# A fused attention and expert layer on eight cores: the gate per token, the attention rows turned two steps later, an early third x tile, key joins in two parts

## The chip, the cores and the metric

One Trainium2 chip. The kernel runs on all 8 cores at once, one of the 8 batch rows on each, with no exchange between cores. The metric is the device time in microseconds of the slowest core, as the median of several runs.

## The reference, cut to what matters

For each batch row `x` [2048 tokens, 1024 features]:

```python
xn = layernorm(x)
q, k, v = split(xn @ w_qkv.T + b_qkv)          # 16 heads of 64
q = silu(q); k = softmax(k, over tokens)
kv = k.T @ v                                    # per head, 64 x 64
out = layernorm(q @ kv) * ln_g + ln_b
gate = sigmoid((xn @ w_g1.T + b_g1) @ w_g2.T + b_g2)
attn = (out * gate) @ w_out.T + b_out
logits = xn @ Wr.T; top 2 of 8 experts, weights by softmax
ffn = sum over the 2 of weight * (xn @ We[e])   # an expert takes at most 769... C rows per batch of 2 x T
return x + attn + ffn
```

(`C = int(Tt*K/Ee*1.5) + 1`, which is 769 for the 2048 tokens of a batch row, the kernel's `CAP`.) The sigmoid is computed as 0.5 + 0.5 tanh(x/2); the factor 0.5 is put into gamma and beta once (L798, L799), so the gated row is `(tanh + 1) * (row * gamma + beta)`.

## The kernel before, in words

Every engine has a program of its own, written out by hand, and all order between them is by semaphores (`wait_ge`, `then_inc`). An engine runs its program in order, so whatever stands behind a wait waits too. `NT` = 16 token tiles of 128 rows, `KC` = 8 feature blocks of 128, `KU` = 32 key units, `NSTEP` = 20 steps of the loop, `NTILE` = 39 tiles of expert rows.

**Rows in.** SyncE requests x tiles 0 and 1, waits for the first half of V's weights (`ld_wv[0]`, issued by GpSimd at L282), and requests tiles 2 to 7 (L235, L245 to L249). For each tile VectorE takes mean and variance (L528 to L531), ScalarE the root (L390), VectorE the reciprocal and -mean/sd (L509, L514), ScalarE writes the normalised rows (L395), TensorE turns them in 8 blocks (L859) and VectorE copies them to `xT` (L519). TensorE starts on V (L872) with tiles 0 to 7 of the first half of the features, then the same tiles' second half, then tiles 8 to 15. GpSimd's next weight load (L303) waits for tile 5.

**Keys, in 32 units `u` (feature block f = u // 4, token quarter c = u % 4).** TensorE: 8 matmuls (L888) into one of 3 banks, then it turns the exponentials of unit u-2 (L897) and multiplies those of u-3 with V (L907), with the router's matmuls (L916) up to u = 12. VectorE: a maximum (L776) per unit, after which ScalarE takes the exponential (L425). Every fourth unit the four quarters are joined: `join_a` (L737, L740) forms the common maximum, ScalarE its exponentials (L430), and `join_b` forms the four scales (L744 to L750) and then, in five more instructions (L754 to L764), adds the four partial products from PSUM into `kv_sb`. The routing (`route()`, L547 to L730: top 2, positions, tables) is a generator whose pieces VectorE runs one a unit from u = 13, where u % 4 is not 3, and the rest in the first four steps of the loop. TensorE turns the logits at u = 15 (L924) and counts positions at u = 23 (L928 to L933). The table that says which token sits in which expert row comes from 32 matmuls of 156 columns (L1052) at step 3.

**The loop, steps `s` (tile i = s - 4).** Per step TensorE runs: a query unit of 8 matmuls (L968; from s = 16 on half of an expert tile, L984), attention of tile i from `q` and `kv_sb` (8 matmuls, L998) into banks 4 and 5, from s = 15 the turning of gathered rows (`turn_rows`, L949), the first half of the gate (L957), a second query unit or expert half, every fourth step the g1 product (L1039), the turning of tile i-1's attention rows (`turn_z`, L1011) and the second half of the gate. VectorE: statistics of the attention rows (L803, L804), the aggregate (L809), from s = 15 a copy of turned gathered rows (L813), then for tile i-1 the gated product `xT = (gt + 1) * turned rows` (L817, one operand in PSUM), then gamma and beta on tile i (L823, L826). GpSimd: weight requests for the experts (L230), then eps, power -0.5 and -mean*rstd in three instructions (L331, L333, L335) on one column each, from s = 12 a gather of expert rows (L345). ScalarE: evictions of the query units with SiLU (L443), tanh of the gate halves (L467, L487), and the normalisation of banks 4 and 5 into `nb` (L472, two instructions). Attention of tile i+1 waits for that normalisation (`n_a`), since it writes the same banks. The gate is computed with the features on the partitions: 4 matmuls of 128 columns for each half.

**Experts.** From n = 5 on TensorE turns tile n+1 of the gathered rows and multiplies tile n with its expert's weights (L984 for the first 8, L1073 for the others); ScalarE evicts with the token's weight (L454), SyncE writes to `eo_d`, GpSimd gathers the next rows (L351).

**Out.** 256 matmuls with `w_out` (L1098); GpSimd gathers each token's two expert rows (L375, L378), VectorE adds them (L833) and x (L839), then adds the projection from PSUM (L848) and the rows are stored.

## Time and profile before

| | us |
|---|---|
| median of 3 runs | 558.05 |
| lowest, highest | 555.39, 559.28 |
| the profiled execution's own time | 558.33 |
| its span on the slowest core (core 7) | 556.6 |
| spans of the 8 cores | 551.0 to 556.6 |

The time is what the runs are compared by; the span runs from the first to the last instruction of one core in the profiled execution. A line of the timeline reads: start, duration, engine, line of the kernel, operation, output, inputs, count, and in brackets the idle time of the engine just before and what ended it.

### The profile page before, as it was taken

The numbers are of one execution on the slowest core, as the hardware profiler recorded it, in microseconds if no ns is written. First come the engines' busy times: TensorE is split into PE (matmuls) and PEld (weight loads), VectorE is DVE, ScalarE is ACT, GpSimd is POOL, SyncE is SP. The second block draws the span as 40 slices with busy tenths as digits, with TensorE's granted clock in tenths as the row PEclk, the third lists the DMA queues.
The fourth block names the chain that finished last, engine by engine and source line by source line (L and its number), as shares of the span: only waits on it lengthen the run. The fifth ranks groups of instructions, "written<-read, shape, count | busy, mean of one in ns | idle before, by whom it ended". The sixth has DMA issues, their size and how long they took to land.

```text
span 556.6 us, 9650 instructions; the slowest of 8 cores (551.0 to 556.6 us)
## 1 busy us (share of the span) xinstructions
PE 476.9 (86%) x2916; PEld 234.7 (42%) x2916; DVE 251.0 (45%) x498; ACT 202.4 (36%) x350; POOL 161.3 (29%) x228
## 2 busy tenths in 40 slices
PE   1489999999897888989888789999999979986994
PEld 1244554445453354445445444444444434432331
DVE  4464631246767665656557611111111101084687
ACT  3265654444454425556545522222222222100000
POOL 3000300007001303334545431142222644363461
PEclk9899999999988889999989999999999998998998
DMA  9799999646996953878897953299435796579997
GB/s 154 228 168 323 244 229 198 183 131 83 154 165 95 142 86 47 111 105 116 114 151 116 203 142 112 95 197 200 132 118 165 203 166 130 165 220 306 339 275 245
DMA packets 43615, 94.00 MB, mean 169 GB/s; under 512 B 6832, under 2 KB 10928, under 8 KB 43568
## 3 DMA queue, kind: packets, MB, share of 16 engines
q0 software_dynamic: 22992, 45.37, 49.9%
q1 hardware_dynamic: 17008, 43.79, 24.0%
q10 hardware_dynamic: 3568, 4.24, 2.3%
q8 instruction: 28, 0.46, 0.4%
q14 instruction: 19, 0.16, 0.1%
HBM read 96.78 MB, written 22.81 MB: 215 GB/s over the span
## 4 chain that ended last, share of the span: by engine, by line
PE 49%; DVE 14%; issue 14%; DMA 12%; ACT 6%; POOL 3%; DVEq 1%; ACTq 0%; SPq 0%; POOLq 0%
PE ps L1073 16%; PE ps L888 9%; PE ps L872 9%; DMA big<-eo_d,sl_i 5%; PE ps L968 3%; ACT qb L454 3%; DMA big<-x_tm 3%; PE ps L984 2%; DMA qb<-xs_d,tok_i 2%; DMA big<-wv_t 2%; ACT nb L472 2%; PE ps L916 1%; DVE xT L817 1%; DVE st L803 1%; PE ps L907 1%
## 5 line engine op out<-in xcount | busy, mean ns | idle before, releaser
L1073 PE MATMUL ps<-wk,xgt 128*128 x496 | 113.3, 382 | 7.2 <-ACT qb L454 5.5
L454 ACT ACTIVATE qb<-ps,wsl 128x512 bf16<-128x512 f32 x78 | 53.6, 688 | 115.5 <-PE ps L1073 99.4
L829 DVE COPY xgt<-pb 128x1024 bf16<-128x1024 bf16 x33 | 22.8, 691 | 129.7 <-PE pb L949 125.8
L1073 PEld LDWEIGHTS ps<-wk,xgt 128*128 128x128 bf16 x496 | 48.5, 98 | 62.5 <-issue 13.8
L1098 PE MATMUL ps<-big,xT 128*128 128x512 bf16 x256 | 60.4, 388 | 4.9 <-DVE big L848 4.9
L872 PE MATMUL ps<-big,xT 128*128 128x512 bf16 x256 | 61.0, 394 | 2.4 <-DMA big<-wv_t 2.3
L888 PE MATMUL ps<-xT,big 128*128 128x512 bf16 x256 | 62.8, 391 | 0.0
L968 PE MATMUL ps<-xT,big 128*128 128x512 bf16 x256 | 60.7, 384 | 0.0
L351 POOL DMA_INDIRECT qb<-xs_d,tok_i x31 | 30.2, 974 | 70.3 <-PE pb L949 68.4
L230 POOL DMA_DIRECT2D wk<-we x64 | 35.4, 591 | 43.9 <-PE ps L888 40.8
L1098 PEld LDWEIGHTS ps<-big,xT 128*128 128x128 bf16 x256 | 23.9, 99 | 36.9 <-issue 12.2
L872 PEld LDWEIGHTS ps<-big,xT 128*128 128x128 bf16 x256 | 25.1, 101 | 31.3 <-issue 6.0
L472 ACT ACTIVATE nb<-ps,rs 128x512 bf16<-128x512 f32 x32 | 23.1, 773 | 41.5 <-POOL rs L335 41.5
L888 PEld LDWEIGHTS ps<-xT,big 128*128 128x128 bf16 x256 | 24.0, 100 | 31.2 <-issue 9.1
L968 PEld LDWEIGHTS ps<-xT,big 128*128 128x128 bf16 x256 | 24.2, 99 | 25.4 <-issue 1.8
L984 PE MATMUL ps<-wk,xgt 128*128 128x512 bf16 x128 | 31.1, 391 | 2.3 <-ACT qb L443 2.3
L949 PE MATMUL pb<-ident_b,qb 128*128 128x128 bf16 x312 | 23.8, 219 | 10.5 <-DMA qb<-xs_d,tok_i 3.2
L776 DVE TENSOR_REDUCE nmx<-ps 128x1 f32<-128x512 f32 x32 | 21.9, 690 | 23.3 <-PE ps L888 21.6
L425 ACT ACTIVATE big<-ps,nmx 128x512 bf16<-128x512 f32 x32 | 22.0, 687 | 27.3 <-DVE nmx L776 27.2
L949 PEld LDWEIGHTS pb<-ident_b,qb 128*128 128x128 bf16 x312 | 18.2, 97 | 26.0 <-issue 25.9
L859 PE MATMUL pb<-ident_b,qb 128*128 128x128 bf16 x128 | 11.4, 241 | 19.3 <-ACT qb L395 19.3
L375 POOL DMA_INDIRECT big<-eo_d,sl_i x16 | 15.3, 958 | 40.2 <-DVE big L839 18.4
(184 smaller groups left out, 581.2 us busy)
## 6 DMA issues: line engine op xcount, KB each, us to landing
big<-x_tm SPq DMA_DIRECT2D x32, 512.0 KB, 10.2
wk<-we POOLq DMA_DIRECT2D x64, 256.0 KB, 10.3
eo_d<-qb SPq DMA_DIRECT2D x39, 256.0 KB
big<-x_fm SPq DMA_DIRECT2D x8, 1024.0 KB, 10.2
xs_d<-qb SPq DMA_DIRECT2D x16, 256.0 KB, 11.5
y<-big SPq DMA_DIRECT2D x16, 256.0 KB
y<-big ACTq DMA_DIRECT2D x16, 256.0 KB
big<-wk_t POOLq DMA_DIRECT2D x2, 1024.0 KB, 29.2
```

The costliest lines, as they stand in the source:

```text
L230: g.dma_start(out=wk8[k][:, 1024 * e:1024 * (e + 1)], in_=we[e][128 * k:128 * (k + 1), :]).then_inc(ld_w[e], 16)
L351: g.indirect_dma_start(out=qb[:, n % 4, :], out_offset=None, in_=xs_d, in_offset=bass.IndirectOffsetOnAxis(ap=tok_i[:, ORDER[n]:ORDER[n] + ...
L454: a.activation(qb[:, 4 + n % 4, 512 * h:512 * (h + 1)], bank(expert_bank(2 * n + h)), AF.Copy, scale=wsl[:, ORDER[n]:ORDER[n] + 1]).then_i ...
L472: m = a.activation(nb[:, i % 2, 512 * h:512 * (h + 1)], bank(4 + h), AF.Identity, bias=rs2[:, i % 2, 3:4], scale=rs2[:, i % 2, 1:2])
L829: v.tensor_copy(xgt[:, m % 2, :], bank_t(6 + m % 2)).then_inc(tg_v, 1)
L872: i = t.matmul(bank(n % 4), xT[:, k, 128 * x:128 * (x + 1)], wstrip(2, h)[:, k, :], start=(k == 0), stop=(k == KC - 1))
L888: i = t.matmul(bank(u % 3), big[:, k, 3072 + 128 * f:3072 + 128 * (f + 1)], xT[:, k, 512 * c:512 * (c + 1)], start=(k == 0), stop=(k == KC ...
L949: i = t.transpose(bank_t(6 if n <= 4 else 6 + n % 2)[:, 128 * k:128 * (k + 1)], qb[:, n % 4, 128 * k:128 * (k + 1)], ident_b[:])
L968: m = t.matmul(bank(n % 3), big[:, k, 7168 + 128 * f:7168 + 128 * (f + 1)], xT[:, k, 512 * c:512 * (c + 1)], start=(k == 0), stop=(k == KC ...
L984: m = t.matmul(bank(expert_bank(2 * n + h)), xgt[:, n % 2, 128 * k:128 * (k + 1)], wk8[k][:, 1024 * b + 512 * h:1024 * b + 512 * (h + 1)], ...
L1073: m = t.matmul(bank(expert_bank(2 * n + h)), xgt[:, n % 2, 128 * k:128 * (k + 1)], wk8[k][:, bass.ds(at, 512)], start=(k == 0), stop=(k == ...
L1098: m = t.matmul(bank((m2 + 4) % 8), xT[:, k, 128 * x:128 * (x + 1)], big[:, k, 512 * h:512 * (h + 1)], start=(k == 0 and x < 8), stop=(k == ...
```

## The change

- SyncE requests x tile 2 together with 0 and 1, ahead of the wait for V's weights.
- `join_b` keeps the scales; the five instructions that add the partial products are a new `join_c`, run one unit later (u % 4 = 0), after that unit's maximum. Routing pieces now run at the units where u % 4 is not 0; TensorE turns the logits at u = 14 and ScalarE's exponential of the routing comes at u = 21. The loop over u is one unit longer.
- The gate is computed with the tokens on the partitions: one matmul of 512 columns for each half (`g1` is the stationary operand).
- VectorE applies gamma and beta to tile i-1 in step i, then copies tile i-2's turned rows from PSUM to `xT` (`xz_v`), then multiplies tile i-1's rows with `gt + 1`, all in SBUF (`z_v`).
- TensorE turns tile i-2 in step i; the loops of TensorE and VectorE are one step longer, and the waits on `z_v` that protected `xT` or bank 6 are now on `xz_v`.

```diff
-            load_x(0)
-            load_x(1)
+            for t in range(3):
+                load_x(t)
             s.wait_ge(ld_wv[0], 16)
-            for t in range(2, 8):
+            for t in range(3, 8):
...
-                if u == 23:
+                if u == 21:
                     a.wait_ge(w0_v, 1)
...
                 v.tensor_scalar(cb[:, 20:24], cb[:, 8:12], cb[:, 17:18], None, op0=ALU.mult).then_inc(dd, 1)
+
+            def join_c(f, n):
+                kb = bank(4 + f % 2)
                 v.wait_ge(kv_pe, 4 * f + 4)
-                v.wait_ge(dd, n + 4)
-                kb = bank(4 + f % 2)
+                v.wait_ge(dd, n)
...
-            for u in range(KU + 4):
+            for u in range(KU + 5):
...
                     join_b((u - 7) // 4, n)
-                    n += 7
+                    n += 4
+                if u >= 8 and u % 4 == 0:
+                    join_c((u - 8) // 4, n)
+                    n += 3
...
-                if 13 <= u < KU and u % 4 != 3:
+                if 13 <= u < KU and u % 4 != 0:
                     next(routing, None)
 
-            for s in range(NSTEP + 1):
+            for s in range(NSTEP + 2):
...
-                if 15 <= s <= NSTEP:
+                if s >= 15:
                     turned = s - 15
                     v.wait_ge(tg_pe, turned + 1)
-                    v.tensor_copy(xgt[:, turned % 2, :], bank_t(6 if turned <= 4 else 7)).then_inc(tg_v, 1)
-                if i >= 1:
-                    v.wait_ge(tz_pe, i)
-                    v.wait_ge(ga_a, 2 * i)
-                    v.scalar_tensor_tensor(
-                        xT[:, :, 128 * (i - 1):128 * i], gt[:, (i - 1) % 2, :].rearrange("p (c n) -> p c n", c=KC),
-                        1.0, bank_t(6).rearrange("p (c n) -> p c n", c=KC),
-                        op0=ALU.add, op1=ALU.mult).then_inc(z_v, 1)
-                if 0 <= i < NT:
-                    v.wait_ge(n_a, i + 1)
-                    v.tensor_tensor(nb[:, i % 2, :], nb[:, i % 2, :], g_rep[:], ALU.mult).then_inc(dd, 1)
+                    v.tensor_copy(xgt[:, turned % 2, :], bank_t(7 if turned == 5 else 6)).then_inc(tg_v, 1)
+                if 1 <= i <= NT:
+                    v.wait_ge(n_a, i)
+                    v.tensor_tensor(nb[:, (i - 1) % 2, :], nb[:, (i - 1) % 2, :], g_rep[:], ALU.mult).then_inc(dd, 1)
                     n += 1
                     v.wait_ge(dd, n)
-                    v.tensor_tensor(nb[:, i % 2, :], nb[:, i % 2, :], b_rep[:], ALU.add).then_inc(n_v, 1)
-            for m in range(6, NTILE):
+                    v.tensor_tensor(nb[:, (i - 1) % 2, :], nb[:, (i - 1) % 2, :], b_rep[:], ALU.add).then_inc(dd, 1)
+                    n += 1
+                if i >= 2:
+                    v.wait_ge(tz_pe, i - 1)
+                    v.tensor_copy(xT[:, :, 128 * (i - 2):128 * (i - 1)],
+                                  bank_t(6).rearrange("p (c n) -> p c n", c=KC)).then_inc(xz_v, 1)
+                if 1 <= i <= NT:
+                    v.wait_ge(dd, n)
+                    v.wait_ge(ga_a, 2 * i)
+                    v.scalar_tensor_tensor(nb[:, (i - 1) % 2, :], gt[:, (i - 1) % 2, :], 1.0,
+                                           nb[:, (i - 1) % 2, :], op0=ALU.add, op1=ALU.mult).then_inc(z_v, 1)
+            for m in range(7, NTILE):
...
-                if u == 15:
+                if u == 14:
                     t.wait_ge(lg_v, 1)
...
                 if n <= 4:
-                    t.wait_ge(z_v, 10 + n)
+                    t.wait_ge(xz_v, 9 + n)
...
                 if n == 6:
-                    t.wait_ge(z_v, NT)
+                    t.wait_ge(xz_v, NT - 1)
+                if n == 8:
+                    t.wait_ge(xz_v, NT)
...
-                for f in range(4 * h, 4 * h + 4):
-                    m = t.matmul(bank((7, 3)[h])[:, 128 * (f % 4):128 * (f % 4 + 1)], wg2_sb[:, 128 * f:128 * (f + 1)],
-                                 g1_sb[:, (i // 4) % 2, 128 * (i % 4):128 * (i % 4 + 1)], start=True, stop=True)
+                m = t.matmul(bank((7, 3)[h]), g1_sb[:, (i // 4) % 2, 128 * (i % 4):128 * (i % 4 + 1)],
+                             wg2_sb[:, 512 * h:512 * (h + 1)], start=True, stop=True)
...
             def turn_z(i):
-                t.wait_ge(n_v, i + 1)
+                t.wait_ge(z_v, i + 1)
                 if i >= 1:
-                    t.wait_ge(z_v, i)
+                    t.wait_ge(xz_v, i)
                 else:
                     t.wait_ge(route_v, 1)
-                if i >= 10:
-                    t.wait_ge(tg_v, min(i - 9, 5))
+                if i >= 9:
+                    t.wait_ge(tg_v, min(i - 8, 7) if i != 14 else 5)
...
-            for s in range(NSTEP + 1):
+            for s in range(NSTEP + 2):
...
-                if i >= 1:
-                    turn_z(i - 1)
+                if i >= 2:
+                    turn_z(i - 2)
...
-            for n in range(5, NTILE):
+            for n in range(6, NTILE):
```

## Rows read from the trace of the kernel before

**Rows 1.** The page: its head, and the chain that ended last by engine

```profile
span 556.6 us, 9650 instructions; the slowest of 8 cores (551.0 to 556.6 us)
...
PE 49%; DVE 14%; issue 14%; DMA 12%; ACT 6%; POOL 3%; DVEq 1%; ACTq 0%; SPq 0%; POOLq 0%
```

**Rows 2.** Windows: busy us of PE, PEld, DVE, ACT, POOL; PEclk, DMA share, GB/s

```profile
138.70:203.70 65.00, 54.92 (x348) 27.66 (x347) 48.12 (x138) 29.44 (x65) 6.38 (x12) 0.92 0.94 138
203.70:285.30 81.60, 69.19 (x537) 40.22 (x538) 48.17 (x77) 44.63 (x75) 34.09 (x70) 0.98 0.70 95
```

**Rows 3.** Timeline of the first 42 us: tiles 2 to 7 arrive

```profile
20.43 0.69 DVE L528 BATCH_NORM_STATS2 st<-big 128x6 f32<-128x512 f32 x1 [8.27 <-DMA big<-x_tm]
...
23.59 0.68 DVE L528 BATCH_NORM_STATS2 st<-big 128x6 f32<-128x512 f32 x1
...
25.59 0.92 POOL L303 DMA_DIRECT2D big<-wv_t  x1 [18.70 <-DMA big<-x_tm]
...
30.00 0.69 DVE L519 COPY xT<-pb 128x1024 bf16<-128x1024 bf16 x1 [0.63 <-PE pb L859]
...
41.12 0.61 PE L859 MATMUL pb<-ident_b,qb 128*128 128x128 bf16 x8 [0.64 <-ACT qb L395]
```

**Rows 4.** Timeline of the key stage and the table behind it

```profile
152.10 0.38 PE L897 MATMUL pb<-ident_b,big 128*128 128x128 bf16 x4 [2.19 <-ACT big L425]
...
152.78 3.49 PE L888 MATMUL ps<-xT,big 128*128 128x512 bf16 x8
...
192.59 0.81 DVE L706 TENSOR_TENSOR rf<-iota_b,hbf 128x624 bf16<-128x624 bf16 x1 [0.45 <-DVE hbf L694]
...
203.70 3.96 PE L1052 MATMUL ps<-big,qb 128*128 128x156 bf16 x32 [2.18 <-DVE big L717]
```

**Rows 5.** Timeline: attention of tile 0 and of tile 11

```profile
209.23 0.61 PE L998 MATMUL ps<-kv_sb,qb 128*128 128x128 bf16 x8
...
278.80 0.61 PE L998 MATMUL ps<-kv_sb,qb 128*128 128x128 bf16 x8
```

**Rows 6.** Timeline of one step of the loop, tile 14

```profile
300.98 0.69 DVE L823 TENSOR_TENSOR nb<-nb,g_rep 128x1024 bf16<-128x1024 bf16 x1 [0.54 <-issue]
...
301.78 0.69 DVE L826 TENSOR_TENSOR nb<-nb,b_rep 128x1024 bf16<-128x1024 bf16 x1
...
302.39 0.69 DVE L803 BATCH_NORM_STATS2 st<-ps 128x6 f32<-128x512 f32 x1
...
303.85 0.21 DVE L809 BATCH_NORM_AGGREGATE mv<-st 128x2 f32<-128x12 f32 x1 [0.17 <-DVE st L804]
...
304.23 0.23 POOL L331 TENSOR_SCALAR rs<-mv 128x1 f32<-128x1 f32 x1 [2.25 <-DVE mv L809]
304.61 0.57 POOL L333 TENSOR_TENSOR rs<-rs,mhalf 128x1 f32<-128x1 f32 x1
...
305.35 0.26 POOL L335 TENSOR_SCALAR rs<-mv,rs 128x1 f32<-128x1 f32 x1 [0.18 <-POOL rs L333]
...
305.57 1.22 DVE L817 SCALAR_TENSOR_TENSOR xT<-gt,pb 128x1024 bf16<-128x1024 bf16 x1 [0.93 <-PE pb L1011]
305.76 1.45 ACT L472 ACTIVATE nb<-ps,rs 128x512 bf16<-128x512 f32 x2 [2.71 <-POOL rs L335]
```

**Rows 7.** The chain that ended last: start, duration, what (the g1 product)

```profile
248.93 1.84 PE ps L1039 x8
```

**Rows 8.** Timeline near the end: gather issues beside additions on VectorE

```profile
493.89 1.22 DVE L839 TENSOR_TENSOR big<-big 128x1024 f32<-128x1024 f32 x1
...
494.28 1.66 POOL L378 DMA_INDIRECT big<-eo_d,sl_i  x1 [0.27 <-issue]
...
538.49 0.95 POOL L378 DMA_INDIRECT big<-eo_d,sl_i  x1 [0.27 <-issue]
```

**Rows 9.** Timeline: tile 12's step, and the loop's end

```profile
285.30 3.19 PE L984 MATMUL ps<-wk,xgt 128*128 128x512 bf16 x8 [2.33 <-ACT qb L443]
...
319.08 0.61 PE L949 MATMUL pb<-ident_b,qb 128*128 128x128 bf16 x8 [1.54 <-DVE xT L817]
```

More of the change, by code:

```diff
@@ L157, in build_nc @@
                                                sem("ga_pe"), sem("ga_a"))
-        at_pe, at_v, at_g, n_v, n_a = sem("at_pe"), sem("at_v"), sem("at_g"), sem("n_v"), sem("n_a")
-        tz_pe, z_v, pp = sem("tz_pe"), sem("z_v"), sem("pp")
+        at_pe, at_v, at_g, n_a = sem("at_pe"), sem("at_v"), sem("at_g"), sem("n_a")
+        z_v, tz_pe, xz_v, pp = sem("z_v"), sem("tz_pe"), sem("xz_v"), sem("pp")
         ld_g = [sem(f"ld_g{i}") for i in range(4)]
@@ L750, in join_b @@
                 v.tensor_scalar(cb[:, 20:24], cb[:, 8:12], cb[:, 17:18], None, op0=ALU.mult).then_inc(dd, 1)
+            def join_c(f, n):
+                kb = bank(4 + f % 2)
                 v.wait_ge(kv_pe, 4 * f + 4)
-                v.wait_ge(dd, n + 4)
-                kb = bank(4 + f % 2)
+                v.wait_ge(dd, n)
                 v.scalar_tensor_tensor(acc[:, 0, :], kb[:, 0:128], cb[:, 20:21], bv_rep[:, 128 * f:128 * (f + 1)],
                                        op0=ALU.mult, op1=ALU.add).then_inc(dd, 1)
-                v.wait_ge(dd, n + 5)
+                v.wait_ge(dd, n + 1)
                 v.scalar_tensor_tensor(acc[:, 1, :], kb[:, 128:256], cb[:, 21:22], acc[:, 0, :],
                                        op0=ALU.mult, op1=ALU.add).then_inc(dd, 1)
-                v.wait_ge(dd, n + 6)
+                v.wait_ge(dd, n + 2)
                 v.scalar_tensor_tensor(acc[:, 0, :], kb[:, 256:384], cb[:, 22:23], acc[:, 1, :],
                                        op0=ALU.mult, op1=ALU.add).then_inc(dd, 1)
-                v.wait_ge(dd, n + 7)
+                v.wait_ge(dd, n + 3)
                 for s in (slice(0, 64), slice(64, 128)):
@@ L1024, in tensor_program @@
                     attention(i)
-                if 15 <= s <= NSTEP:
+                if s >= 15:
                     turn_rows(s - 15)
@@ L1085, in tensor_program @@
                     t.wait_ge(ld_wo, 64)
-                    t.wait_ge(z_v, NT)
+                    t.wait_ge(xz_v, NT)
                     t.wait_ge(n_a, NT)
```

## The prediction

> **What bounds the kernel now.** I read the page first (the span and the chain that ended last), then the stages in a table of windows, then the timeline inside each stage that the change touches. The profiled execution took 558.33 us with a span of 556.6, so 1.7 lie outside; the median of three runs is 558.05, and the two agree. No engine is full: TensorE holds 49% of the chain, VectorE 14% and bare issue 14% [rows 1]. Of the stages, the end of the key stage with the routing (138.7 to 203.7) shows VectorE busy 48.1 of 65.0 us in many short dependent instructions, and the token loop up to its 12th tile (203.7 to 285.3) shows TensorE busy 69.2 of 81.6 [rows 2]. Everything behind the loop (the experts from 319 on, then the gather of their rows) waits for TensorE's order or for transfers started from it; it moves as a block, so what the first 319 us win or lose arrives at the end.
>
> **Part 1, x tile 2 requested at once.** VectorE starts tile 2 at 20.43 and tile 3 at 23.59, 3.15 a tile; from tile 3's start to the turning of tile 7 at 41.12 pass 17.5 us, 0.7 of it a wait for a slow TensorE (0.63 idle at 30.00) [rows 3]. From 41.12 on TensorE has a backlog and runs without a gap to the keys. With tile 2 early, the chain starts with tile 3 as soon as that lands. Tile 2 landed at 20.4 and tile 5 at 25.6 (GpSimd's wait) [rows 3], 1.7 a tile, so tile 3 came at about 22.1 (an estimate). Its request now goes out later, behind a wv_t load that shares the engines with tile 2, but the bytes ahead of it are the same. Tile 7 is turned at 22.1 + 16.8 = 38.9: 2.2 won. Bounds: a full tile (3.2) and the 0.7 more; nothing, or 1 lost, if wv_t comes late. The weights for V and the keys keep some slack, so I let it through. I take -2.2.
>
> **Part 2, key joins in two parts, routing a unit earlier.** The instructions are the same; VectorE is the engine that ends this stage, so moving them gives only its waits. Today a join keeps the next maximum back; TensorE then sits 2.19 idle at 152.10 and its next unit of eight matmuls takes 3.49 instead of 1.9, for which VectorE itself waits later. Split, the maximum comes about 0.7 earlier; about 1.0 of VectorE's wait goes, and so does the 0.45 ahead of the first table comparison at 192.59: 1.4. The table matmuls started at 203.70 after 2.18 idle and took 3.96 for 32 of 156 columns, 0.124 each, which is the 1.2 GHz level; at 2.4 GHz it would be about half [rows 4]. They now start at 202.3 after an idle time of about 0.8 (TensorE arrived at 201.5 and is not earlier, since the table load of ScalarE stands behind the last join's exponential). I count half of the 1.8: 0.9. Sum -2.3; bounds 0 and -4.
>
> **Part 3, the loop.** Attention starts at 209.23 for tile 0 and at 278.80 for tile 11: 69.6 for 11 steps, 6.32 each [rows 5]. A step is a circle: when ScalarE has normalised a tile, VectorE multiplies it by gamma and adds beta (0.69 each, starting 0.80 apart), and only then takes the statistics of the next tile; the aggregate, three GpSimd instructions and ScalarE's pair close it, from 300.98 to 307.21 in the step shown [rows 6]. The change takes gamma and beta of this tile out of the circle. What is left, from the aggregate's start: 1.91 to the ScalarE pair, 1.45 for it, 0.14 + 0.61 attention, 0.09, and 1.46 for the statistics: 5.67. TensorE needs (69.19 - 3.96 - 3 x 1.84) / 12 = 5.0 in a plain step [rows 2, 4, 7], so it does not bound there; in the three steps with the g1 product of 1.84 it needs about 6.75. VectorE has 1.67 + 0.8 + 0.7 + a copy of 0.69 + the product of 1.22 = 5.1. Gate by token costs nothing: one matmul of 512 columns for four of 128, the same columns. By this alone the loop to tile 11 takes 3 x 6.75 + 8 x 5.67 + 0.5 = 66.1, 3.5 less.
>
> But look at what stands beside GpSimd's three instructions. Today it is the product at 305.57 or a copy, each with one operand in PSUM, and the three take 0.23, 0.57 and 0.26 in all 16 steps, the spread under 0.02 [rows 6]. After the change it is gamma, beta and the new product, each with **both inputs in SBUF**. Near the end of the run a GpSimd gather issue that reads its indices takes 0.95 alone, but 1.66 when it starts at 494.28 inside a VectorE add of two SBUF operands that ends at 495.11; it ends 0.83 after that add, as if it had been held until then [rows 8]. Nine more gather issues behind it end 0.81 to 0.83 after such an add, in bf16 and in f32. So I let each GpSimd instruction wait for the VectorE instruction that got there first. From the aggregate's start: gamma 0.12 to 0.81, so the first GpSimd instruction ends at about 0.95; beta 0.92 to 1.61, so the second ends at 2.07; the third is ready at 2.25, but the product (beta + 0.61 + 0.61) started at 2.14 and runs to 3.36; it ends at about 3.5, and ScalarE starts at 3.68 instead of 1.91. A plain step becomes 7.43. Bounds for the place: 5.67 (nothing held) and 7.43.
>
> The Trainium skill's page "SBUF — State Buffer", section "Who interferes with whom", says that a VectorE instruction with two SBUF inputs contends with a GpSimd one that reads SBUF, and that the loser is blocked for the whole instruction. By that rule all three instructions are held, as above; by the rows alone only gather issues are shown to be, and that reading's sum is the first rival's, 546.6, and the rule's is 560.2.
>
> At 7.43 TensorE idles 2.4 in a plain step. Idle times of 2.19, 2.18 and 2.33 were each followed by matmuls at half rate (eight in 3.19 at 285.30), one of 1.54 was not [rows 4, 9]. So a slowed step follows: attention 0.4 later, the turn late, so that the product no longer stands ahead of the third GpSimd instruction; such a step comes to 6.9. Tile by tile: 5.7 (nothing to gate yet), 7.0, 8.7 (g1, slowed), 7.45, 7.4, 6.9, 6.75, 7.45, 7.4, 6.9, 6.75 = 78.4, 8.8 more than 69.6. The third instruction misses by 0.1 to 0.2 only and will win now and then; I take +7.5, bounds -3.5 and +13.
>
> **Part 4, from tile 11 to the experts.** The wait for the last query rows (2.33 at 285.30 [rows 9]) stays, about 0.3 longer. With tiles 12 to 15 the copy of gathered rows stands between the aggregate and gamma; only the second and third instructions are held, by 0.6: 6.25 a step against 6.32. Sum 0. At the end the turning of rows no longer waits 1.54 for the last product [rows 9], and 0.4 comes back through a later tanh: -1.1. Bounds -3.7 and +0.5 together. The new semaphore waits of TensorE (the turned copy, later turns) are met by then; queued behind them are an expert's half and its eviction, with most of a step to spare. GpSimd's weight and gather requests sit behind its three instructions and move with them; the weights have slack.
>
> **Sum.** -2.2 - 2.3 + 7.5 + 0 - 1.1 = +1.9: 558.33 + 1.9 = 560.2 us. By the median it would be 559.9; I keep 560.2.
>
> **Rivals.** (a) *Nothing is held*: small instructions of one column slip through. Loop -3.5, tiles 11 to 15 -2.0, tail -1.7, with parts 1 and 2 -11.7: 546.6. For it: no row shows these three forms held. Against it: the ten gather issues. (b) *The third instruction gets in ahead of the product*: ScalarE starts at 2.66, a plain step 6.4, the loop 71.8 (+2.2), in all -3.4: 554.9. For it the narrow margin; against it that the gap of 0.18 ahead of the third is in every step. (c) *The other side: TensorE's clock.* If the idle time of the plain steps lets it fall ahead of every g1 step, each of the three takes 8.7; the loop is 82.3 (+12.7), and of part 2 the clock's share goes: -2.2 - 1.4 + 12.7 - 1.1 = +8.0: 566.3. It decides as soon as plain steps idle over some 2 us in a row; the place is tiles 1 to 10. (d) That x tile 2 only delays wv_t: costs the 2.2, inside the range.
>
> **How the numbers follow.** Chances: forecast 0.52, (a) 0.12, (b) 0.20, (c) 0.16. The forecast's own spread is about 3 either way from the loop and 2 from parts 1 and 2. A measurement here can tell about 1% from no change, 552.5 to 563.6. Faster: (a) 0.12, a third of (b) 0.06, 0.01 of the rest: 0.19. Slower: most of (c) 0.14 and an edge of the forecast 0.06: 0.20. Same: 0.61. The range leaves out (a) and the far edge of (c): 549.5 to 567.
>
> **What would show it.** Right: GpSimd's three instructions longer than 0.23, 0.57 and 0.26, their ends just behind VectorE's; ScalarE starting about 3.6 behind the aggregate in plain steps; attention starts 7 and more apart; matmul groups at half rate in the loop; tile 3's statistics near 22; the table matmuls under 3.5 long. Wrong: the three at today's lengths and steps of 5.7, which gives 547; or a tile 3 as late as now; or TensorE's first table matmul still behind 203.

## The result, and the profile after

The change makes the kernel 0.56% slower: 561.28 us, median of 9 runs (558.70 to 562.54), against 558.04, median of 9 (555.39 to 569.54); ratio 1.0056 [1.0034, 1.0079]. The profiled execution took 562.36 with a span of 560.7. The prediction was 560.2. The 569.54 is one execution in a slower state of the chip, which the ratios leave out. Beside the kernels built later the kernel before took 554.1 to 554.7 as a median, so kernels are compared by their ratio to it, not by microseconds.

The page of the changed kernel, head and chain by engine. It hardly differs from [rows 1]:

```profile
span 560.7 us, 9492 instructions; the slowest of 8 cores (547.0 to 560.7 us)
...
PE 48%; issue 15%; DVE 13%; DMA 11%; ACT 6%; POOL 5%; DVEq 1%; ACTq 0%; SPq 0%; POOLq 0%
```

The windows that answer to [rows 2], of the same lengths: 65 us up to the table's matmuls, and 81.6 behind them, which here end 3.7 ahead of tile 11's attention (us, busy of PE, PEld, DVE, ACT, POOL; clock, DMA share, GB/s):

```profile
132.41:197.41 65.00, 55.61 (x362) 27.72 (x360) 49.21 (x143) 28.94 (x65) 7.60 (x15) 0.95 0.91 137
197.41:279.01 81.60, 67.44 (x400) 33.87 (x401) 46.42 (x76) 38.76 (x65) 39.80 (x59) 0.90 0.49 84
```

The table's matmuls start 6.3 earlier. In the loop GpSimd is busy 39.8 instead of 34.1, and TensorE's mean clock is 0.90 instead of 0.98. Both stand behind the time that the loop takes. The timeline of the changed kernel, the places of [rows 3 to 5] and [rows 9]:

```profile
17.66 3.57 PE L880 MATMUL ps<-big,xT 128*128 128x512 bf16 x8 [3.52 <-DMA big<-wv_t]
19.08 0.69 DVE L528 BATCH_NORM_STATS2 st<-big 128x6 f32<-128x512 f32 x1 [3.54 <-DMA big<-x_tm]
36.46 0.61 PE L867 MATMUL pb<-ident_b,qb 128*128 128x128 bf16 x8 [0.64 <-ACT qb L395]
...
197.41 2.35 PE L1061 MATMUL ps<-big,qb 128*128 128x156 bf16 x32 [0.39 <-DVE big L717]
...
201.32 0.61 PE L1007 MATMUL ps<-kv_sb,qb 128*128 128x128 bf16 x8
...
282.72 0.61 PE L1007 MATMUL ps<-kv_sb,qb 128*128 128x128 bf16 x8
...
289.54 3.38 PE L993 MATMUL ps<-wk,xgt 128*128 128x512 bf16 x8 [2.88 <-ACT qb L443]
```

Tile 3 starts at 19.08, not 23.59. The table's 32 matmuls take 2.35 instead of 3.96. The attention of tile 0 is 7.9 earlier, and that of tile 11 is 3.9 later: the loop takes 81.4 instead of 69.6. At 289.54 the wait for the last query rows is 2.88 instead of 2.33, and the eight matmuls behind it take 3.38 where they took 3.19 [rows 9].

One plain step of the changed loop (timeline), against [rows 6]:

```profile
238.91 0.21 DVE L814 BATCH_NORM_AGGREGATE mv<-st 128x2 f32<-128x12 f32 x1 [0.17 <-DVE st L809]
239.03 0.67 DVE L821 TENSOR_TENSOR nb<-nb,g_rep 128x1024 bf16<-128x1024 bf16 x1
239.29 0.50 POOL L331 TENSOR_SCALAR rs<-mv 128x1 f32<-128x1 f32 x1 [3.07 <-DVE mv L814]
239.80 0.69 DVE L824 TENSOR_TENSOR nb<-nb,b_rep 128x1024 bf16<-128x1024 bf16 x1
239.93 1.00 POOL L333 TENSOR_TENSOR rs<-rs,mhalf 128x1 f32<-128x1 f32 x1
240.41 0.68 DVE L828 COPY xT<-pb 128x1024 bf16<-128x1024 bf16 x1
241.01 1.21 DVE L833 SCALAR_TENSOR_TENSOR nb<-gt,nb 128x1024 bf16<-128x1024 bf16 x1
241.10 1.25 POOL L335 TENSOR_SCALAR rs<-mv,rs 128x1 f32<-128x1 f32 x1 [0.18 <-POOL rs L333]
242.51 1.45 ACT L472 ACTIVATE nb<-ps,rs 128x512 bf16<-128x512 f32 x2 [3.89 <-POOL rs L335]
244.10 0.61 PE L1007 MATMUL ps<-kv_sb,qb 128*128 128x128 bf16 x8 [2.42 <-ACT nb L472]
```

GpSimd's one-column instructions last 0.50, 1.00 and 1.25 instead of 0.23, 0.57 and 0.26. Read each end beside VectorE's: gamma ends at 239.70 and L331 at 239.79; beta at 240.49 and L333 at 240.93; the product at 242.22 and L335 at 242.35. The copy at 240.41, whose source is in PSUM, holds nothing: L333 ends 0.44 behind beta, as it does behind a multiplication with no copy after it (hold_two_inputs below). ScalarE starts 3.60 behind the aggregate, not 1.91. What follows in the next step, with the g1 product:

```profile
244.76 3.57 PE L977 MATMUL ps<-xT,big 128*128 128x512 bf16 x8
...
248.26 1.91 PE L1048 MATMUL ps<-xT,wg_sb 128*64 128x512 bf16 x8
...
250.11 0.62 PE L1020 MATMUL pb<-ident_b,nb 128*128 128x128 bf16 x8
...
250.83 1.45 ACT L472 ACTIVATE nb<-ps,rs 128x512 bf16<-128x512 f32 x2 [4.75 <-PE pb L1020]
```

After 2.42 idle the q unit takes 3.57 instead of 1.89; the g1 product and the turn stand behind it in TensorE's order, and ScalarE waits for the turn (nb has two buffers). That step takes 8.41, at a mean granted clock of 0.80; the plain step ahead of it took 7.38 at 1.00.

**Reading all eight cores.** The time is that of the slowest core, and its stages are not typical. So each profile is read here as means over its cores: the start of attention of tile 0; from there to tile 11; from 11 to 15; from 15 to the end of the span. The ratio is that of the timed runs. What each kernel is stands in the next section.

```
kernel                              tile 0  0 to 11  11 to 15  rest    ratio to before
before                              208.25  69.59    28.36     247.08
after                               202.39  80.55    28.18     244.53  1.0056 [1.0034, 1.0079]
loop_only                           205.58  78.87    27.49     243.51  1.0132 [1.0092, 1.0171]
x_tile_alone                        203.34  69.59    28.18     245.41  0.9944 [0.9924, 0.9964]
parts12                             201.95  69.59    27.45     245.44  0.9897 [0.9866, 0.9929]
vector_waits                        201.84  70.36    29.15     243.68  0.9939 [0.9918, 0.9960]
copy_first                          201.67  74.52    29.34     242.70  1.0002 [0.9980, 1.0025]
turn_early_copy_first               201.61  71.94    26.90     244.17  0.9927 [0.9901, 0.9953]
turn_early_copy_first_query_first   201.63  71.39    25.23     244.83  0.9858 [0.9827, 0.9889]
all_free                            201.91  71.04    25.23     244.36  0.9902 [0.9878, 0.9927]
held_turn_and_query_first           201.72  81.18    25.09     243.17  1.0027 [1.0008, 1.0047]
hold_two_inputs                     207.18  74.22    28.42     244.05  1.0068 [1.0029, 1.0106]
hold_one_input                      205.91  69.29    28.33     246.17  0.9994 [0.9970, 1.0017]
parts12_query_first                 201.48  69.59    25.24     246.03  0.9841 [0.9816, 0.9865]
```

The rest differs between cores of one profile by more than most effects here: 238.8 to 249.8 in the changed kernel. On core 7 it was 249.2, and 249.3 in the kernel before.

### The profile page after: what moved, and what is told of

Same layout as the page of the kernel before. It is cut to its first block, busy times and chain, and to the rows that moved or that the text cites. A ratio compares the mean times of both kernels' runs of the same rounds, so it can differ in the third digit from the quotient of the medians.

```text
span 560.7 us, 9492 instructions; the slowest of 8 cores (547.0 to 560.7 us)
## 1 busy us (share of the span) xinstructions
PE 480.2 (86%) x2820; PEld 230.0 (41%) x2820; DVE 259.4 (46%) x514; ACT 202.7 (36%) x350; POOL 177.0 (32%) x228
## 4 chain that ended last, share of the span: by engine, by line
PE 48%; issue 15%; DVE 13%; DMA 11%; ACT 6%; POOL 5%; DVEq 1%; ACTq 0%; SPq 0%; POOLq 0%
PE ps L1082 16%; PE ps L880 9%; PE ps L977 5%; PE ps L896 5%; DMA big<-eo_d,sl_i 5%; PE ps L993 4%; ACT qb L454 3%; DMA big<-wv_t 3%; DMA qb<-xs_d,tok_i 2%; PE ps L1007 2%; PE ps L924 1%; POOL rs L333 1%; DMA big<-x_tm 1%; ACT nb L472 1%; POOL rs L335 1%
## 5 line engine op out<-in xcount | busy, mean ns | idle before, releaser
L837 DVE COPY xgt<-pb 128x1024 bf16<-128x1024 bf16 x32 | 22.1, 691 | 126.0 <-PE pb L959 122.1
L977 PE MATMUL ps<-xT,big 128*128 128x512 bf16 x256 | 68.5, 420 | 0.0
L896 PE MATMUL ps<-xT,big 128*128 128x512 bf16 x256 | 60.2, 379 | 0.0
L977 PEld LDWEIGHTS ps<-xT,big 128*128 128x128 bf16 x256 | 26.9, 106 | 33.1 <-issue 10.5
L896 PEld LDWEIGHTS ps<-xT,big 128*128 128x128 bf16 x256 | 23.4, 98 | 29.9 <-issue 6.7
L778 DVE TENSOR_REDUCE nmx<-ps 128x1 f32<-128x512 f32 x32 | 22.1, 691 | 23.3 <-PE ps L896 21.3
L959 PE MATMUL pb<-ident_b,qb 128*128 128x128 bf16 x312 | 23.7, 218 | 10.2 <-DMA qb<-xs_d,tok_i 4.0
L331 POOL TENSOR_SCALAR rs<-mv 128x1 f32<-128x1 f32 x16 | 6.4, 400 | 65.6 <-DVE mv L814 65.6
```

Of the source, the lines that this page charges most:

```text
L778: v.tensor_reduce(nmx[:, u:u + 1], bank(u % 3), AX.X, ALU.max, negate=True).then_inc(mx_v, 1)
L896: i = t.matmul(bank(u % 3), big[:, k, 3072 + 128 * f:3072 + 128 * (f + 1)], xT[:, k, 512 * c:512 * (c + 1)], start=(k == 0), stop=(k == KC ...
L959: i = t.transpose(bank_t(6 if n <= 4 else 6 + n % 2)[:, 128 * k:128 * (k + 1)], qb[:, n % 4, 128 * k:128 * (k + 1)], ident_b[:])
L977: m = t.matmul(bank(n % 3), big[:, k, 7168 + 128 * f:7168 + 128 * (f + 1)], xT[:, k, 512 * c:512 * (c + 1)], start=(k == 0), stop=(k == KC ...
```

## Experiments

**The parts one by one.** First the loop's part alone: the diff without the edits to x tile 2 (SyncE's requests) and to the key joins and the routing.

> The kernel before with the loop's part of the change alone. Theory (the three held GpSimd instructions and the slowed steps behind them make the loop from tile 0 to tile 11 last 81.4 us instead of 69.6): the time is before + 11.8 = 569.8, the loop 81 to 82, and the attention of tile 0 stays at 209.2. Rival (part of the longer loop comes from its earlier start, in which weights or rows are not there yet): the loop takes under 79 and the time is under 567.

Measured: ratio 1.0132; the loop 78.9 as a mean, 78.0 to 81.2 by core. GpSimd's three have means of 0.40, 0.97 and 0.57 over the 16 steps, as in the changed kernel. So the loop's part is the loss. The numbers came out on the rival's side (78.87 as a mean, a time of 560.25), but not for its reason: core 6 starts at 203.2, as early as cores of the changed kernel, and its loop takes 78.1, while core 0 starts at 206.0 and takes 81.2. What differs is how many of the three steps with a g1 product take 8.4 and not 6.73: 12 of 24 over the cores here, 20 of 24 in the changed kernel, 1.65 each. Between 209 and 272 us the mean granted clock is 0.92 to 0.95 by core here, 0.89 to 0.92 there and 1.00 in the kernel before; why it falls less often here stays open. By the ratio the loss is 7.3 us, 4.5 under the expected 11.8: at the mean of the cores the loop costs 9.3, not core 7's 11.8, and a stage behind it is shorter (the last static expert matmul starts 21.9 behind the last of tile 15's attention, 23.45 before).

Then x tile 2 alone:

```
-            load_x(0)
-            load_x(1)
+            for t in range(3):
+                load_x(t)
             s.wait_ge(ld_wv[0], 16)
-            for t in range(2, 8):
+            for t in range(3, 8):
```

> The kernel before with x tile 2 requested at once, nothing else. Theory (the chain of statistics starts with tile 3 as soon as it lands, and all behind moves as a block): the mean over the cores of the first key matmul falls from 89.3 to 90.7 in the four profiles with the old start to 87.1, attention of tile 0 from 206.7 to about 204, the time to 2.7 under before, 551.7 (0.995). Rival (the keys' weights or the routing give it back): the keys start at 87.1 but attention of tile 0 stays over 205.5.

Measured: the first key matmul at 87.0, attention of tile 0 at 203.3, ratio 0.9944. All as expected.

And both parts ahead of the loop, with the old loop:

> The kernel before with x tile 2 early and the key joins in two parts, the loop as before. Theory (both parts are true gains, and the loop is a block of 69.6): attention of tile 0 at 201.3, its loop 69.6, the time 558.0 - 7.9 = 550.1. Rival (what these parts win, the old loop or the transfers behind it give back): attention of tile 0 at 201.3 but the time at 553 or more.

Measured: ratio 0.9897, 5.7 won; attention of tile 0 at 201.95; the loop 69.59, the same as before to a hundredth. The key stage is 84.3 long here, 85.9 in x_tile_alone, and the table's matmuls take 2.35 instead of 2.9 as a mean. By the ratios the x tile gives 3.1 of the 5.7 and keys and table 2.6. By the stages: from the first key matmul to attention of tile 0 pass 114.6 to 114.7 in all nine kernels with the split joins, and 116.4 to 117.6 in the five without. That the time fell by 5.7 and not 7.9 is mostly the choice of cores: 7.9 was core 7 against core 7. The four profiles with neither part have tile 0 at 205.6 to 208.3, x_tile_alone at 203.3, and the nine with both at 201.5 to 202.4.

**Does VectorE hold GpSimd, and which instructions do it?** Two kernels put VectorE instructions into the old loop, beside GpSimd's three; they change nothing that is computed:

```
                     v.bn_aggr(mv2[:, i % 2, :], st2[:, i % 2, :]).then_inc(at_v, 1)
+                    if i < 11:
+                        for j in range(2):
+                            v.tensor_tensor(xgt[:, j, :], g_rep[:], b_rep[:], ALU.mult)
...
```

> The kernel before, with two more VectorE instructions behind each aggregate of tiles 0 to 10: gamma times beta, 128x1024 bf16, both in SBUF, into a buffer that nobody reads yet (0.69 each). Theory (two SBUF inputs hold GpSimd): L331 ends 0.1 behind the first (0.5 long instead of 0.23), L333 0.44 behind the second (1.0 instead of 0.57), L335 stays at 0.26 or waits for the next one; ScalarE starts 0.7 later. Rival (GpSimd's lengths in the changed kernel come from something else there, such as its own weight requests): 0.23, 0.57 and 0.26 in all tiles.

and, in place of the last line, `v.tensor_reduce(acc[:, j, 0:1], g_rep[:], AX.X, ALU.max)`:

> The kernel before, with two more VectorE instructions behind each aggregate of tiles 0 to 10 that read one operand in SBUF: the maximum over gamma's 1024 columns, into an unused column. Theory (only two SBUF inputs hold GpSimd): 0.23, 0.57 and 0.26 stay, although VectorE is busy reading SBUF all the while (0.7 to 1.2 each). Rival (any busy VectorE reading SBUF holds it): lengths as in the run with two inputs or longer.

Timeline of hold_two_inputs, one step on core 0:

```profile
238.61 1.24 DVE L812 TENSOR_TENSOR xgt<-g_rep,b_rep 128x1024 bf16<-128x1024 bf16 x2
238.87 0.47 POOL L331 TENSOR_SCALAR rs<-mv 128x1 f32<-128x1 f32 x1 [3.61 <-DVE mv L809]
239.48 0.80 POOL L333 TENSOR_TENSOR rs<-rs,mhalf 128x1 f32<-128x1 f32 x1
...
240.46 0.26 POOL L335 TENSOR_SCALAR rs<-mv,rs 128x1 f32<-128x1 f32 x1 [0.18 <-POOL rs L333]
240.87 1.45 ACT L472 ACTIVATE nb<-ps,rs 128x512 bf16<-128x512 f32 x2 [3.04 <-POOL rs L335]
```

and of hold_one_input, core 3:

```profile
239.91 2.29 DVE L812 TENSOR_REDUCE acc<-g_rep 128x1 f32<-128x1024 bf16 x2
240.16 0.23 POOL L331 TENSOR_SCALAR rs<-mv 128x1 f32<-128x1 f32 x1 [3.62 <-DVE mv L809]
240.55 0.57 POOL L333 TENSOR_TENSOR rs<-rs,mhalf 128x1 f32<-128x1 f32 x1
241.29 0.26 POOL L335 TENSOR_SCALAR rs<-mv,rs 128x1 f32<-128x1 f32 x1 [0.18 <-POOL rs L333]
```

The two multiplications (1.24 together, issued 0.6 apart) hold L331 to 0.47 and L333 to 0.80, which ends 0.43 behind them; the loop grows by 4.6. The two reductions keep VectorE busy on SBUF for 2.29, all through GpSimd's chain, and the three keep 0.23, 0.57 and 0.26; the loop is 69.3. So a VectorE that is busy reading SBUF is not enough. A reduction is another kind of instruction, though. That it is the second SBUF operand and not the kind shows in the product, which in the kernel before has one operand in PSUM (timeline, core 7):

```profile
243.22 1.22 DVE L817 SCALAR_TENSOR_TENSOR xT<-gt,pb 128x1024 bf16<-128x1024 bf16 x1 [0.15 <-PE pb L1011]
243.24 0.23 POOL L331 TENSOR_SCALAR rs<-mv 128x1 f32<-128x1 f32 x1 [3.62 <-DVE mv L809]
243.62 0.57 POOL L333 TENSOR_TENSOR rs<-rs,mhalf 128x1 f32<-128x1 f32 x1
```

The first two keep 0.23 and 0.57 all inside it, while beside the same instruction with both operands in SBUF (L833 of the changed kernel) L335 takes 1.25. My 1.0 for L333 was 0.2 too much, as the instructions overlap.

**Take the hold away in the changed kernel.** In two ways. First only by a wait:

```
+                if 0 <= i < NT:
+                    v.wait_ge(at_g, i + 1)
                 if 1 <= i <= NT:
                     v.wait_ge(n_a, i)
                     v.tensor_tensor(nb[:, (i - 1) % 2, :], nb[:, (i - 1) % 2, :], g_rep[:], ALU.mult)...
...
```

> The changed kernel with one wait added: VectorE starts gamma only when GpSimd's third instruction has ended. Theory (held GpSimd): the three take 0.23, 0.57 and 0.26 again, ScalarE starts 1.9 behind the aggregate, a plain step is bound by VectorE at about 6.5 (1.9 of waiting, 3.2 of the four instructions, 1.46 of statistics), the loop about 73, the time 553. Rival (VectorE's own amount of work or TensorE's order bounds the step): the added wait costs its 1.9 in each of 16 steps, the time 570 or more.

The groups of that run, core 4 (line, instruction, count, busy, mean ns):

```profile
L333 POOL TENSOR_TENSOR rs<-rs,mhalf 128x1 f32<-128x1 f32 x16 | 9.1, 570 | 2.4 <-POOL rs L331 0.2
L335 POOL TENSOR_SCALAR rs<-mv,rs 128x1 f32<-128x1 f32 x16 | 4.2, 262 | 2.8 <-POOL rs L333 2.8
L331 POOL TENSOR_SCALAR rs<-mv 128x1 f32<-128x1 f32 x16 | 3.8, 235 | 66.9 <-DVE mv L814 66.9
```

An added wait of 1.7 per step shortens the loop by 10.2 (80.55 to 70.36), ratio 0.9939. So the held instructions set the changed loop, the lower clock too: with them free no g1 step takes over 6.74, and between 209 and 272 us the granted clock is 1.00 on all eight cores. The other way was VectorE's order: the copy of the turned tile, whose source is PSUM, from behind beta to ahead of gamma.

> The changed kernel with VectorE's copy of the turned tile (its source in PSUM) moved from behind beta to ahead of gamma, nothing else. Theory (an instruction of two SBUF inputs holds GpSimd's three): the three run beside the copy and a gap, take 0.23 to 0.3, 0.57 and 0.26 to 0.4; ScalarE starts 1.9 to 2.1 behind the aggregate; a plain step takes 6.0, the loop to tile 11 about 68.5 instead of 81.4, the time 548. Rival (the longer step comes from TensorE's order, the turn two steps behind): VectorE only waits 0.7 more for the turn, a step is as long or longer, the time 561 to 569.

Measured: 0.25, 0.63 and 0.40 as means on core 6 (so the third is still held in part), but the loop 74.5 and the ratio 1.0002, where 548 would have been 0.982. The timeline of core 6 shows what I had missed:

```profile
221.54 1.45 ACT L472 ACTIVATE nb<-ps,rs 128x512 bf16<-128x512 f32 x2 [4.66 <-PE pb L1020]
221.54 0.69 DVE L821 COPY xT<-pb 128x1024 bf16<-128x1024 bf16 x1 [4.05 <-PE pb L1020]
```

ScalarE and VectorE both wait for the turn, which stands behind the second q unit. So a second limit lies under the first, and the turn two steps behind makes it: the normalisation needs the buffer of the tile two back. Turning it ahead of that q unit:

```
+                if 2 <= i < 11:
+                    turn_z(i - 2)
                 if s < 16:
                     q_unit(2 * s + 1)
...
-                if i >= 2:
+                if i >= 11:
                     turn_z(i - 2)
```

> Copy first, and TensorE turns the tile two steps back right behind the gate's first half instead of behind the step's second q unit (tiles 0 to 8). Theory (in copy_first ScalarE's normalisation and VectorE's copy both waited for that turn, up to 4.6 us, because nb has two buffers; that is the second cause of the 8.4 and 7.1 us steps): no wait of ScalarE on the turn is left, ScalarE starts 1.9 to 2.3 behind the aggregate, a plain step takes 5.7 to 6.0, one with the g1 product 6.75; the loop to tile 11 takes 67 to 69 (74.5 in copy_first, 69.6 in the kernel before), the time 6 under copy_first's 553.75, so 547 to 548. Rival (the slow steps are TensorE's clock alone, and the turn's place is no matter): the loop stays at 73 or more, the time at 552 or more.

Measured: the loop 71.9, ratio 0.9927, 549.77 us, so 3 to 5 of loop more than the theory had and 1 less than the rival. The waits on the turn are gone and the plain steps are 6.2 to 6.3, not 5.7 to 6.0, because the copy now comes at once and gamma reaches L333. Timeline of core 0:

```profile
218.49 0.68 DVE L825 TENSOR_TENSOR nb<-nb,g_rep 128x1024 bf16<-128x1024 bf16 x1
218.55 1.06 POOL L333 TENSOR_TENSOR rs<-rs,mhalf 128x1 f32<-128x1 f32 x1
```

**The third wait beside it.** ScalarE evicts the last query rows of a block behind a normalisation that waits for GpSimd:

```
                     a.activation(gt[:, i % 2, 0:512], bank(7), AF.Tanh, scale=0.5).then_inc(ga_a, 1)
+                    if s < 16 and p == 3:
+                        q_evict(2 * s + 1)
                     a.wait_ge(at_g, i + 1)
...
```

(The eviction's old place behind the normalisation is skipped in these steps.)

> The run above, and in each fourth step ScalarE evicts the last query rows of a block ahead of its wait for the normalisation. Theory (attention of tiles 4, 8 and the expert half ahead of tile 12 wait for that eviction, 2.3 each before and after): 0.5 to 1 is won at tiles 4 and 8 each and 2 at tile 12, in all 3 under the run above. Rival (the eviction only takes the place of the normalisation, which then holds the same attention): within 1 of the run above.

Measured: 0.5 at tiles 4 and 8 each, and the step into tile 12 from 8.0 (9.4 on core 7) to 5.8; ratio 0.9858, 3.8 us under the run above, of which the stages up to tile 15 show 2.2. This is the theory.

To weigh these two waits with the hold left in:

> The changed kernel, GpSimd's instructions still held (VectorE's order untouched), with the turn of the tile two steps back ahead of the second q unit, and the last query rows' eviction ahead of the normalisation. It tells the held instructions apart from the two waits that stand beside them. Theory (the held third instruction sets the plain step at 7.4, and the turn behind a slowed q unit the g1 step at 8.4): the lengths stay 0.5, 1.0 and 0.9 to 1.25; g1 steps fall to about 7.4, those before tiles 4 and 8 from 8.0 to 7.4, the ones at 6.45 rise to 7.4, since the product no longer comes late; the loop is 79 instead of 80.6, the step into tile 12 falls from 10.0 to 7.5, the time is 4 under the changed kernel's, 0.998 of before. Rival (TensorE's lower clock alone makes the g1 steps 8.4): they stay at 8.4, the loop over 80.5.

The groups of that run, core 0:

```profile
L333 POOL TENSOR_TENSOR rs<-rs,mhalf 128x1 f32<-128x1 f32 x16 | 15.5, 970 | 2.4 <-POOL rs L331 0.2
L335 POOL TENSOR_SCALAR rs<-mv,rs 128x1 f32<-128x1 f32 x16 | 14.1, 882 | 2.8 <-POOL rs L333 2.8
```

and the g1 step of core 0 (timeline):

```profile
245.67 1.01 PE L1009 MATMUL ps<-kv_sb,qb 128*128 128x128 bf16 x8 [2.43 <-ACT nb L474]
...
246.90 1.06 PE L1022 MATMUL pb<-ident_b,nb 128*128 128x128 bf16 x8
...
247.75 2.51 PE L979 MATMUL ps<-xT,big 128*128 128x512 bf16 x8
...
250.45 1.26 POOL L335 TENSOR_SCALAR rs<-mv,rs 128x1 f32<-128x1 f32 x1 [0.18 <-POOL rs L333]
```

The loop and the time are the rival's, the g1 steps are divided. With the turn early the third instruction is held in each of tiles 1 to 10 (0.88 as a mean over all 16, 0.57 in the changed kernel). Of the 24 g1 steps 16 take 8.2 to 8.4, all three on core 0, and 8 take the theory's 7.38, all three on core 4. The granted clock tells them apart: 0.80 over core 0's step from 245.67, half for its first 3.3 us, and 1.00 over core 4's first g1 step. So a lower clock makes the 8.4, but the hold alone already takes 7.38, where the changed kernel's g1 step at full clock takes 6.74. The loop is 81.2 (79.1 to 82.3 by core). The steps into tiles 4 and 8 did fall from 8.0 to 7.5, and tile 12's from 8.5 to 10.0 down to 6.4, so the ratio is 1.0027. While the hold is there the early turn wins nothing; and with the hold out (vector_waits) the clock does not fall.

**The best of both.** The hold taken out altogether (gamma waits for at_g behind the early copy):

> The changed kernel with the turn early, the query rows first, the copy first and then a wait of gamma for GpSimd's third instruction. Theory (in the run without that wait L333 is held by gamma, 0.87 instead of 0.57): 0.23, 0.57 and 0.26 in all tiles, ScalarE 1.9 behind the aggregate, a plain step falls from 6.24 to 5.9 to 6.1 (VectorE is then nearly full), the loop to 69.5, the time 1.5 to 2 under that run's, 0.983 of before. Rival (VectorE bounds the step once it waits 0.9 more): steps of 6.3 and over, 0.987 or more.

Measured: 0.23, 0.57 and 0.26, plain steps 5.6 to 6.5 (one of 7.6 on three cores), but the g1 steps rise to 7.64, the loop is 71.0 and the ratio 0.9902. The ratio is the rival's; what makes it is not the plain steps but the g1 steps. Its timeline, core 2:

```profile
239.41 1.22 DVE L837 SCALAR_TENSOR_TENSOR nb<-gt,nb 128x1024 bf16<-128x1024 bf16 x1 [0.17 <-DVE nb L832]
...
240.89 0.61 PE L1024 MATMUL pb<-ident_b,nb 128*128 128x128 bf16 x8 [0.74 <-DVE nb L837]
```

The wait makes the product late, and now the early turn waits for it in front of the q unit and the g1 product. By the stages this kernel and the one without the wait are level (71.04 and 71.39), while the ratios differ by 0.4%, with intervals that touch ([0.9878, 0.9927] and [0.9827, 0.9889]); whether there is a difference stays open.

The old loop with both parts ahead of it, and the query rows first:

> The loop of before with x tile 2 early and the keys in two parts (parts12), and the last query rows' eviction ahead of the normalisation. Theory: the step into tile 12 falls from 8.2 to 9.5 to about 6.5, tiles 0 to 11 stay at 69.6 or win 0.3, the time is 2 under parts12, 0.986 of before, level with the best so far. Rival (the experts' weights are late as soon as tile 12 comes earlier): the step into tile 12 falls but the static experts are longer by as much, 0.990.

Measured: 546.56 us, ratio 0.9841 [0.9816, 0.9865]. Tiles 0 to 11 take 69.59 again, 11 to 15 take 25.24 instead of 27.45, and the static experts end 23.5 behind tile 15's attention as before, so no weight was late. It has the lowest ratio of all, 8.8 us under before, though its interval overlaps that of turn_early_copy_first_query_first. It has nothing of the new loop.

## Why the prediction was right, and where it was not

The time and the sign were right, and so was the mechanism of the loop. That the time came so close is in part luck: the loop's term was 3.5 too small, and the terms ahead of it and behind it won 3.0 more than forecast.

**Part 1** (forecast -2.2): -4.7 on core 7, between 41.12 [rows 3] and 36.46. Over the cores the first key matmul came at 87.0 in x_tile_alone, against 90.7, 89.1, 90.3 and 89.3 in the four profiles with the old start, 89.8 as a mean: -2.8. The step that failed is the landing of tile 3, put at 22.1 by 1.7 a tile; its statistics began at 19.08. The bound (3.9) held the mean, not core 7. The figure over the cores is the safer one: in the profile of the kernel before the first key matmul comes at 88.5 to 92.9 by core.

**Part 2** (forecast -2.3): -1.4 by the starts of tile 0 in x_tile_alone and parts12 (203.3 to 201.95). Measured from the first key matmul, which leaves out how late the keys began, it is 116.8 as a mean of the five kernels with the old joins against 114.7: -2.1. The chain was right: the table's matmuls take 2.35, at full rate. They took 3.8 as a mean over the cores only in the profile shown, and 2.9 to 3.4 in the others with the old keys.

**Part 3** (forecast +7.5): +11.0 over the cores, +11.8 on core 7, inside the bounds. The mechanism was right: held by two SBUF inputs, ends right behind VectorE's, ScalarE 3.60 behind the aggregate where 3.68 was forecast, plain steps of 7.38 where 7.43 was. Shown by vector_waits and the two hold runs, not only argued. By "Who interferes with whom" of the Trainium skill's page "SBUF — State Buffer", the loser is blocked for the whole instruction; the runs agree, and L333's end 0.44 behind the blocker is 0.3 more than that of the other two. The step that failed is the tile-by-tile list: it let one g1 step run at the lower clock (8.7) and two at 6.75. On core 7 all three took 8.4, over the cores 20 of 24, which was rival (c)'s mechanism: +3.0 against the list. The steps into tiles 4 and 8 took 8.0 instead of 7.45, +1.1, because the last query rows are evicted behind the late normalisation; the forecast took that wait up only for tile 12. The other six came out 1.1 shorter, two of them at 6.46 and 6.45, with L335 at 0.26: in them and in the g1 steps the product came too late to hold it. Together +3.0: from the list's 78.4 to the measured 81.4. The other 1.3 I had taken off myself, from 8.8 to 7.5, for a third instruction that would win now and then: the list already had those. One reading of the rows was off without harm: of the nine further gather issues that were held, six stand behind the one at 494.28 and three ahead of it.

**Part 4** (forecast 0 and -1.1): the static experts ended 1.6 earlier behind tile 15's attention (21.9, 23.45), tiles 11 to 15 took -0.2. As forecast, the wait of 1.54 is gone and the tanh comes later: TensorE's wait for it at the loop's end grew from 1.08 to 1.63. A wait of 0.75 for a copy of gathered rows, which the forecast did not name, went too.

Forecast +1.9; by stages over the cores -5.9 + 11.0 - 0.2 - 2.6 = +2.4; by the timed runs +0.56%, 3.1 us. The -5.9 holds more than parts 1 and 2: the four profiles with neither have tile 0 at 206.7 as a mean, the one of the kernel before at 208.25. The rest (-2.6) is 1.6 from part 4 and 1.0 that no step named; it is smaller than its spread over the cores. The gain of the parts that win 1% and the loss of the loop cancel nearly, which is why the result looks like a change that does little.

**Rivals.** (a) fell: L331 was held in tiles 1 to 10, L333 in every tile from 1 on, L335 in about every other one of tiles 1 to 10. (b), the third instruction getting ahead of the product, came true only behind a late turn, in five of the tiles 1 to 10: in the g1 steps, and in two plain steps, which took 6.45, near its 6.4; it did not make the loop 71.8. (c) had the loop nearest (82.3 forecast, 81.4 on core 7, 80.6 over the cores; the forecast's own was 77.1); its 566.3 was too high because the loop was 1.7 shorter over the cores and the start, the table and the static experts won more than its sum had. (d) had its wait: V's first matmul went from 16.25 to 17.66 on core 7, its wait for wv_t from 2.34 to 3.52; it cost less than the early tile won.

## What to carry to other kernels

Ahead of moving work off a circle of dependences, list what will stand beside each short instruction of the other engines: moved VectorE work cost nothing by its own length here, it cost by having two SBUF operands beside three one-column GpSimd instructions. When a stall's cause is removed, look at the same trace for the next wait of the same instruction (the turn, then the clock); three of them stood one behind another here. And split a change that moves little before judging it: parts of -1.0% and +1.3% were inside this one, and an eviction moved by a few lines gave the old loop another half per cent (0.9897 to 0.9841).

## What was not expected of the hardware

GpSimd's `pow` (L333) ended 0.42 to 0.45 behind the VectorE instruction that held it, in all kernels in which it was held, while the two tensor_scalar instructions mostly ended 0.07 to 0.14 behind. None of the runs tells why.

The same idle time of TensorE was followed by either rate. Timeline of turn_early_copy_first, the first step with a g1 product, on core 0:

```profile
215.24 0.97 PE L1007 MATMUL ps<-kv_sb,qb 128*128 128x128 bf16 x8 [2.43 <-ACT nb L472]
```

and on core 1:

```profile
213.35 0.61 PE L1007 MATMUL ps<-kv_sb,qb 128*128 128x128 bf16 x8 [2.42 <-ACT nb L472]
...
214.46 1.89 PE L977 MATMUL ps<-xT,big 128*128 128x512 bf16 x8
```

The granted clock is 0.52 on core 0 (215.20 to 218.50) and 1.00 on core 1 (213.30 to 217.00). Core 0 needs 8.39 to its next attention (223.63), core 1 6.73 (220.08), and the loops of this kernel are 71.3 or 73.0 by core. So what I read from three idle times of 2.2 to 2.3 [rows 4, 9] was a tendency: a gap of 2.4 puts 1.65 at stake, and doesn't fix it.

The dynamic experts, the same instructions in all cores, took 139.3 to 144.7 us from core to core of the changed kernel's profile (first to last start), a spread of 5.4 where the whole effect was 3.1. Which core is the slowest changes from run to run, so a stage is better compared over all eight.
